# Encoders: one weight quarter per group kept in SBUF, column sums on GpSimd

**Profiler page.** The page is one execution under the profiler, slowest core; times in us unless marked ns, Lnnn a source line. Parts: engine busy times, 40 slices in busy tenths (PEclk is TensorE's granted clock), DMA queues, the critical chain, the costliest instruction groups (busy, mean ns, idle before and its releaser), DMA issues. The chain is left out here.

```text
span 2988.2 us, 31279 instructions
## 1 busy us (share of the span) xinstructions
PE 2664.0 (89%) x11488; PEld 2163.8 (72%) x11488; DVE 2107.3 (71%) x2001; ACT 985.0 (33%) x1248; POOL 1158.0 (39%) x509
## 2 busy tenths in 40 slices
PE   7999899998897988989699999779998699994596
PEld 5888788876775867778588888668886577773474
DVE  6445766798779977586558999895557278888425
ACT  3223322444344444333312222223222333332334
POOL 3010200420544012100047777666664568788100
PEclk9999999999999999999899999789999899997798
DMA  7676866899888998877633333446663633331300
GB/s 293 215 260 208 327 235 232 300 325 392 313 302 333 373 393 297 302 279 266 217 87 90 87 90 110 130 111 175 180 177 113 195 92 99 100 94 43 134 29 0
DMA packets 445036, 597.49 MB, mean 200 GB/s; under 512 B 32706, under 2 KB 303954, under 8 KB 435028
## 3 DMA queue, kind: packets, MB, share of 16 engines
q1 hardware_dynamic: 318532, 467.46, 45.8%
q10 hardware_dynamic: 125296, 127.96, 12.9%
q0 software_dynamic: 1056, 0.08, 0.1%
HBM read 470.58 MB, written 124.78 MB: 199 GB/s over the span
## 5 line engine op out<-in xcount | busy, mean ns | idle before, releaser
L341 ACT ACTIVATE enc_w_hi<-enc_w_a 128x1024 fp32r<-128x1024 f32 x238 | 252.2, 1060 | 610.8 <-DVE enc_w_a L492 464.5
L674 PE MATMUL acc<-moving_hi,enc_w_hi 128*128 128x512 f32 x960 | 384.0, 400 | 63.6 <-DVE enc_w_lo L496 57.0
L622 POOL TENSOR_TENSOR op_a<-op_a,op_b 128x1024 f32<-128x1024 f32 x60 | 170.6, 2864 | 669.8 <-DMA op_b<-enc_h 386.5
L937 PE MATMUL qkv_ps<-moving_hi,s_in 128*128 128x512 f32 x1280 | 400.7, 394 | 26.5 <-DMA s_in<-encoded 26.5
L1182 POOL TENSOR_TENSOR qkv_prod<-q,k 128x2048 f32<-128x2048 f32 x64 | 295.8, 4625 | 330.9 <-ACT k L844 240.1
L674 PE MATMUL acc<-spare_hi,enc_w_hi 128*128 128x512 f32 x944 | 374.3, 396 | 49.6 <-DVE enc_w_lo L496 49.6
L492 DVE TENSOR_TENSOR enc_w_a<-enc_w_a,enc_w_b 128x1024 f32<-128x1024 f32 x170 | 246.7, 1451 | 225.0 <-DMA enc_w_b<-in_w_stream 223.3
L674 PE MATMUL acc<-moving_lo,enc_w_hi 128*128 128x512 f32 x960 | 379.3, 395 | 0.0
L674 PE MATMUL acc<-moving_hi,enc_w_lo 128*128 128x512 f32 x960 | 378.6, 394 | 0.0
L496 DVE TENSOR_TENSOR enc_w_lo<-enc_w_a,enc_w_hi 128x1024 fp32r<-128x1024 f32 x238 | 307.8, 1293 | 92.5 <-ACT enc_w_hi L341 92.4
L674 PE MATMUL acc<-spare_lo,enc_w_hi 128*128 128x512 f32 x944 | 371.4, 393 | 0.0
(11 more groups left out here) (204 smaller groups left out, 4869.7 us busy)
## 6 DMA issues: line engine op xcount, KB each, us to landing
enc_w_a<-in_w_stream SPq DMA_DIRECT2D x238, 512.0 KB, 4.4
enc_w_b<-in_w_stream SPq DMA_DIRECT2D x170, 512.0 KB, 5.7
s_in<-encoded SPq DMA_DIRECT2D x512, 128.0 KB, 2.5
ln_ring<-enc_z SPq DMA_DIRECT2D x128, 256.0 KB, 7.5
attended<-attn_staged ACTq DMA_DIRECT2D x128, 256.0 KB, 2.9
a_in<-attended SPq DMA_DIRECT2D x256, 128.0 KB, 2.2
op_a<-enc_h SPq DMA_DIRECT2D x28, 1024.0 KB, 14.4
op_b<-enc_h SPq DMA_DIRECT2D x20, 1024.0 KB, 16.8
```

Of the source, the lines that this page charges most:

```text
L341: nc.scalar.activation(w_hi[:, t % KS, :, :], w_a[:, t % KS, :, :], ACT.Copy).then_inc(w_hi_made, 1)
L622: nc.gpsimd.tensor_tensor(a[:, 2 * u:2 * u + 2, :], a[:, 2 * u:2 * u + 2, :], b[:, 2 * u:2 * u + 2, :], parts[2]).then_inc(op_summed, 1)
L674: last = nc.tensor.matmul(bank(step, j), a[:, k, j * P:(j + 1) * P], b[:, k, :], start=q == 0 and k == 0 and i == 0, stop=q == 1 and k == ...
L937: last = nc.tensor.matmul(ps[:, g % BANKS, :], s_in[:, x % RING, c, a, :], weights[w][:, c, :], start=start and i == 0, stop=stop and i == ...
```

**Timings so far.**

| what | value |
|---|---|
| median of three executions | 2988.93 us |
| profiled execution, its own time | 2990.24 us |
| its span | 2988.2 us |
| PE / PEld busy | 2664.0 us (89%) / 2163.8 us (72%) |
| DVE / ACT / POOL busy | 2107.3 / 985.0 / 1158.0 us |
| bytes moved | 597.49 MB, mean 200 GB/s |
| weight loads, first quarter | 238 of 512 KB, 4.4 us from issue to landing |
| weight loads, second quarter | 170 of 512 KB, 5.7 us from issue to landing |
| last matmul of the encoders starts | 1450.9 us |

**Computes.**

```python
def enc(W1, b1, g, be, W2, b2):                    # twice: er and ei
    h = gelu(_ln(x @ W1.T + b1, g, be), approximate=False)   # x: 1024 x 2048, W1: 2048 x 2048
    return (h @ W2.T + b2).reshape(Bsz, N, D)                # W2: 2048 x 2048
sr, si = enc(er_...), enc(ei_...)
...  # complex attention over 4 rows, superposition, measurement -> z
h = concatenate([z, r_x], axis=1)
h = maximum(h @ W_top1 + b_top1, 0.0)              # the r_x part of it is a fifth group of columns
h = maximum(h @ W_top2 + b_top2, 0.0)
y = h @ W_top3
```

**Change tried.**

- Each phase gets one weight quarter that all of its products use, (0, 0) in the phases of products 5, 3, 6 and (1, 1) in those of 1, 4, 7, 2. It is loaded once per group, in two halves, into a buffer `kept`, and all sums add from it. The buffer `w_b` for the second quarter is gone. A group takes 7 quarter loads instead of 12. The combinations themselves stay as they were.
- `kept` has one slot per half: its load for the next group waits for the last sum that read the slot.
- Products 3 and 4, which use the kept quarter alone, are split directly from `kept`.
- The ring of high halves goes from four slots to three (`KH`), and ScalarE waits for the sub-step three back before it writes one.
- The layer norm's ring goes from nine slots to seven, and GpSimd adds squares one sub-step earlier.
- The column sums move from VectorE to GpSimd with the same operands and waits.

```diff
--- before.py
+++ after.py
@@ -34,10 +34,10 @@
 
 def encoders(nc, dram, w_stream, x_stream, enc_cols, moving_hi, moving_lo, base):
 
-    KT, BH, KS = IN // P, BATCH // 2, 4
+    KT, BH, KS, KH = IN // P, BATCH // 2, 4, 3
     ADD, SUB = ALU.add, ALU.subtract
-    W_OF = {1: ((0, 0), (1, 1), ADD), 2: ((1, 0), (1, 1), ADD), 3: ((0, 0),), 4: ((1, 1),),
-            5: ((0, 0), (0, 1), ADD), 6: ((1, 0), (0, 0), SUB), 7: ((0, 1), (1, 1), SUB)}
+    KEPT = {0: (0, 0), 1: (1, 1)}
+    W_OF = {1: ((0, 0), ADD), 2: ((1, 0), ADD), 3: (), 4: (), 5: ((0, 1), ADD), 6: ((1, 0), SUB), 7: ((0, 1), SUB)}
     X_OF = {1: ((0, 0), (1, 1), ADD), 2: ((0, 0),), 3: ((0, 1), (1, 1), SUB), 4: ((1, 0), (0, 0), SUB),
             5: ((1, 1),), 6: ((0, 0), (0, 1), ADD), 7: ((1, 0), (1, 1), ADD)}
     FIRST, SECOND = (5, 3, 6), (1, 4, 7, 2)
@@ -92,10 +92,13 @@
         return X_OF[OPS[o][2]] if o < PROJ else ((0, 0),)
 
     def w_loads(t):
-        return sum(len(w_parts(x)[:2]) for x in range(t % KS, t + 1, KS))
+        return sum(len(w_parts(x)) == 2 for x in range(t % KS, t + 1, KS))
 
     def w_sums(t):
-        return sum(len(w_parts(x)) == 3 for x in range(t))
+        return sum(len(w_parts(x)) == 2 for x in range(t))
+
+    def group_starts(t):
+        return t < SUBS and t % 2 == 0 and (t == 0 or STEPS[t // 2][4] != STEPS[t // 2 - 1][4])
 
     def op_loads(o, q):
         return sum(len(x_parts(x)[:2]) for x in range(o % 4, o + 1, 4))
@@ -136,7 +139,7 @@
     def sends(n, kind):
         return n if kind == 2 else n // 2
 
-    LN, LN_RING = 64, 9
+    LN, LN_RING = 64, 7
     LN_BASE = (90, 130)
 
     def ln_at(x):
@@ -181,8 +184,9 @@
         spare_hi, spare_lo = sb("spare_hi", [P, 16, BH], F32R), sb("spare_lo", [P, 16, BH], F32R)
         op_b = [at(f"op_b{u}", [P, 16, BH], (base, where["spare_hi"])[u]) for u in range(2)]
         op_a = [at(f"op_a{u}", [P, 16, BH], (base + 2 * SLOT, where["spare_lo"])[u]) for u in range(2)]
-        w_hi, w_lo = sb("enc_w_hi", [P, KS, 4, 256], F32R), sb("enc_w_lo", [P, KS, 4, 256], F32R)
-        w_b, w_a = at("enc_w_b", [P, KS, 4, 256], where["enc_w_hi"]), at("enc_w_a", [P, KS, 4, 256], where["enc_w_lo"])
+        w_hi, w_lo = sb("enc_w_hi", [P, KH, 4, 256], F32R), sb("enc_w_lo", [P, KS, 4, 256], F32R)
+        w_a = at("enc_w_a", [P, KS, 4, 256], where["enc_w_lo"])
+        kept = sb("enc_w_kept", [P, 2, 4, 256])
         stage = sb("enc_stage", [P, 10, BH])
         sum_i, sum_r = sb("colsum_i", [P, 2, BH]), sb("colsum_r", [P, 2, BH])
         hi_ring = at("enc_hi_ring", [P, 2, BH], where["colsum_r"])
@@ -193,6 +197,7 @@
         stat = ctx.enter_context(nc.psum_tensor("stat", [P, 4, 512], F32))
 
         w_landed = [sem(f"w_landed{i}") for i in range(KS)]
+        kept_landed = [sem("kept_landed0"), sem("kept_landed1")]
         op_landed = [sem(f"op_landed{i}") for i in range(8)]
         w_summed, w_hi_made, w_lo_made, w_used = sem("w_summed"), sem("w_hi_made"), sem("w_lo_made"), sem("w_used")
         op_summed, op_hi_made, op_lo_made = sem("op_summed"), sem("op_hi_made"), sem("op_lo_made")
@@ -251,12 +256,21 @@
         @block.sync
         def _(sp):
             def load_w(t):
-                if t >= KS:
-                    sp.wait_ge(w_used, t - KS + 1)
-                g = STEPS[t // 2][1]
-                for to, (r, k) in zip((w_a, w_b), w_parts(t)[:2]):
-                    sp.dma_start(to[:, t % KS, :, :], w_stream[((g * 2 + r) * 2 + k) * 2 + t % 2, :, :, :]
+                f, g, p, o, n = STEPS[t // 2]
+                if len(w_parts(t)) == 2:
+                    if t >= KS:
+                        sp.wait_ge(w_used, t - KS + 1)
+                    r, k = w_parts(t)[0]
+                    sp.dma_start(w_a[:, t % KS, :, :], w_stream[((g * 2 + r) * 2 + k) * 2 + t % 2, :, :, :]
                                  ).then_inc(w_landed[t % KS], 16)
+
+            def load_kept(n, q):
+
+                f, g = GROUP_AT[n]
+                if n:
+                    sp.wait_ge(w_summed, w_sums(2 * last_step(n - 1) + q) + 1)
+                r, k = KEPT[f % 2]
+                sp.dma_start(kept[:, q, :, :], w_stream[((g * 2 + r) * 2 + k) * 2 + q, :, :, :]).then_inc(kept_landed[q], 16)
 
             def wait_rows(upto):
                 for x in range(upto - LN_RING + 1, upto + 1):
@@ -301,9 +315,13 @@
                         sp.wait_ge(sq_added, squares_before(y + 1) + (y % 16 == 0))
                 sp.dma_start(ring[:, x % LN_RING, :], dram["z"][e, c, half, :, :]).then_inc(ln_moved[x % LN_RING], 16)
 
-            load_op(0, 0), load_w(0), load_op(0, 1), load_w(1), load_op(1, 0), load_w(2)
+            load_op(0, 0), load_kept(0, 0), load_w(0), load_op(0, 1), load_kept(0, 1), load_w(1), load_op(1, 0), load_w(2)
             sp.dma_start(cols[:, :, :, :], enc_cols).then_inc(cols_landed, 16)
             for t in range(SUBS + 2):
+                if t and group_starts(t + 3):
+                    load_kept(STEPS[(t + 3) // 2][4], 0)
+                if t and group_starts(t + 2):
+                    load_kept(STEPS[(t + 2) // 2][4], 1)
                 if t + 3 < SUBS:
                     load_w(t + 3)
                 for o, q in loads(t):
@@ -332,13 +350,15 @@
                 nc.scalar.activation(op_slot(o, q, 1), op_slot(o, q, 0, raw=True), ACT.Copy).then_inc(op_hi_made, 1)
 
             def split_w(t):
-                if len(w_parts(t)) == 3:
+                if t >= KH:
+                    act.wait_ge(w_used, t - KH + 1)
+                if len(w_parts(t)) == 2:
                     act.wait_ge(w_summed, w_sums(t) + 1)
+                    source = w_a[:, t % KS, :, :]
                 else:
-                    act.wait_ge(w_landed[t % KS], 16 * w_loads(t))
-                    if t >= KS:
-                        act.wait_ge(w_used, t - KS + 1)
-                nc.scalar.activation(w_hi[:, t % KS, :, :], w_a[:, t % KS, :, :], ACT.Copy).then_inc(w_hi_made, 1)
+                    act.wait_ge(kept_landed[t % 2], 16 * (STEPS[t // 2][4] + 1))
+                    source = kept[:, t % 2, :, :]
+                nc.scalar.activation(w_hi[:, t % KH, :, :], source, ACT.Copy).then_inc(w_hi_made, 1)
 
             def acc_made(step, j):
                 if j:
@@ -482,18 +502,24 @@
                                         SUB).then_inc(op_lo_made, 1)
 
             def sum_w(t):
-                parts = w_parts(t)
-                if len(parts) < 3:
+                if len(w_parts(t)) < 2:
                     return
                 dve.wait_ge(w_landed[t % KS], 16 * w_loads(t))
+                dve.wait_ge(kept_landed[t % 2], 16 * (STEPS[t // 2][4] + 1))
                 if t >= KS:
                     dve.wait_ge(w_used, t - KS + 1)
                 into = w_a[:, t % KS, :, :]
-                nc.vector.tensor_tensor(into, into, w_b[:, t % KS, :, :], parts[2]).then_inc(w_summed, 1)
+                nc.vector.tensor_tensor(into, into, kept[:, t % 2, :, :], w_parts(t)[1]).then_inc(w_summed, 1)
 
             def split_w(t):
                 dve.wait_ge(w_hi_made, t + 1)
-                nc.vector.tensor_tensor(w_lo[:, t % KS, :, :], w_a[:, t % KS, :, :], w_hi[:, t % KS, :, :].bitcast(F32),
+                if len(w_parts(t)) == 2:
+                    source = w_a[:, t % KS, :, :]
+                else:
+                    if t >= KS:
+                        dve.wait_ge(w_used, t - KS + 1)
+                    source = kept[:, t % 2, :, :]
+                nc.vector.tensor_tensor(w_lo[:, t % KS, :, :], source, w_hi[:, t % KH, :, :].bitcast(F32),
                                         SUB).then_inc(w_lo_made, 1)
 
             def acc_made(step, j):
@@ -542,26 +568,6 @@
                         nc.vector.tensor_tensor(u.bitcast(F32R), u, hi_ring[:, y % 2, :], SUB).then_inc(f_lo, 1)
                         y += 1
 
-            started = set()
-
-            def add_columns(step):
-                f, g, p, o, n = STEPS[step]
-                if layer(g) != "l1":
-                    return
-                at, e = COLSUMS[step], encoder(g)
-                for kind, r, half in EARLY.get(p, ()) + LATE.get(p, ()):
-                    into = colsum(e, half)
-                    dve.wait_ge(drained, DRAINED[step + 1])
-                    if (e, half) not in started:
-                        started.add((e, half))
-                        nc.vector.tensor_tensor(into, unit(n, kind, 0), unit(n, kind, 1), ADD).then_inc(colsummed, 1)
-                        at += 1
-                    else:
-                        for j in range(2):
-                            dve.wait_ge(colsummed, at)
-                            nc.vector.tensor_tensor(into, into, unit(n, kind, j), ADD).then_inc(colsummed, 1)
-                            at += 1
-
             def centre(x):
                 e, rows, half, c = ln_of(x)
                 dve.wait_ge(stats_made, 4 * e + 2 - half)
@@ -589,7 +595,6 @@
                     drain((t - 3) // 2)
```

(27 more changed lines are left out.)

**After the run.** Change in run time: -0.81%.

The kernel after takes 2965.12 us (median of five, 2961.45 to 2966.8) against 2988.93 us before: ratio 0.9919, 95% interval 0.9903 to 0.9936, 24 us faster. The profiled execution after is the fastest of its five (2961.45 us) and the one before took 2990.24 us, so that the two spans, 2959.7 and 2988.2 us, lie 28.5 us apart.

A forecast was written before the change was run, and what follows sets the result against it. TensorE was taken to bound the encoders, idle for 106.6 us on late low halves of weights. 43 us of waits and 5 us of clock gained, 5 us lost to tighter rings: 43 us less, 2946 us, range 2908 to 2978.

The forecast's parts named there:

- fewer weight bytes: Encoders' weight loads: the change removes 170 of 408 loads, 87 MB of the 598 MB moved.
- The step that failed: TensorE's waits for low halves of weight tiles after the first 75 us: half of 85 us, 43 us, goes.
- the start: First 75 us: 21 us of TensorE's 106.6 us of waits for low halves lie here and stay.
- the crowded stretch: 750 to 1125 us: about a sixth of the traffic goes, DMA share falls from 0.92 to near 0.77.
- calm stretch: 1350 to 1450 us: DMA share 0.76 and TensorE never idle, taken to show small waits at such a share.
- The clock: TensorE's granted clock, 0.96 from 750 to 1125 us: some 5 us of the lower clock come back.
- Tighter rings: High-half ring of three slots, layer norm ring of seven, single kept slot per half: give back 5 us.
- the feared waits of SyncE for the kept slot: SyncE's in-order queue holds back weight loads: 5 us lost at each of 13 group changes, 3010 us; slower 0.08.
- VectorE's relief: First two phases: VectorE loses 47 us of column sums where it has slack; GpSimd takes about 110 us, off the path.

**Why the prediction was right in direction and too large in size.**

It forecast 2946 us, 43 us faster; measured were 2965.12 us, 24 us faster (ratio 0.9919, 0.9903 to 0.9936), inside the range of 2908 to 2978 us. The range was 70 us wide, and the forecast itself promised 19 us more than came.

**The main cause: fewer weight bytes.** With the second weight quarter's loads thinned from 512 KB to 128 KB in the kernel before, and the same instructions on every engine, the kernel took 2965.74 us against 2989.75 us; with the full change except for the column sums it took 2960.94 us. The column sums moved alone gave 2992.55 us. So the 24 us come from the bytes that are gone, as predicted, and in sum none of them from relieving VectorE, also as predicted. (The 170 loads that are gone are 89 MB, not the 87 MB of the prediction; nothing hangs on it.)

**Where the encoders got shorter.** Their idle time on TensorE fell from 113.2 to 91.6 us and their last matmul moved from 1450.9 to 1426.6 us. The attention stage's first wait for stored rows became 4.1 us shorter too (22.3 to 18.2 us), which the prediction did not have.

**The step that failed** was the size of one term. Of the 85 us that TensorE waited for low halves of the weights after the start, the prediction took half, 43 us, to go. 25 us went (106.6 to 81.8 us of waits for a low half), and 22 us of all idle time. The reasoning was that the crowded stretch from 750 to 1125 us would see its DMA share fall from 0.92 to near 0.77, and that in a calm stretch with such a share (1350 to 1450 us, 0.76) TensorE did not idle. The share did fall to 0.77, but TensorE still idled for 43 us there (45 us before), and the two middle phases of the encoders took 369.5 us instead of 364.8 us. The calm stretch was no model for the crowded one: no change of phase falls in it, so that GpSimd was busy for 0.0 us of its 100 us and VectorE for 66 us, against 320 of 375 us.

**What held the rest** are the start, 21 us, which the prediction had set apart, and the changes of phase, about 59 us of the remaining 91.6 us of idle time. At the changes GpSimd adds new operands, 128x1024 at a time, while VectorE has to sum and split weights and split the operands. At the change near 1100 us VectorE worked without a gap, and its 128x1024 addition took 3.4 us instead of 1.2 us where it started while GpSimd was adding. With GpSimd's operand additions cut to 64 columns and all transfers kept, the kernel took 2912.49 us, 53 us less than after the change, and the idle time fell to 52.9 us. Some 11 us of that came at the start, where the first operands are added too. With the operands' second loads thinned to a quarter instead, it took 2944.79 us, 20 us less. So bytes still count at these places, and GpSimd's additions more than twice as much as the bytes that were cut. The two gains may overlap and can't be added. How much of the 53 us is VectorE's slowing, and how much the time that GpSimd's additions take themselves, stays open.

VectorE's losses have a fixed size: 3.40 less 1.22 us and 4.50 less 2.28 us are both 2.2 us, about the 2.3 us of one GpSimd addition (two ran in 4.68 us). The Trainium skill, in "SBUF — State Buffer", section "SBUF: two separate sides", says that a VectorE instruction with two SBUF inputs and a GpSimd one that reads SBUF exclude each other for a whole instruction, and that the one which starts first goes first. The trace agrees: the losses are one GpSimd addition long, and the VectorE addition that began 0.11 us ahead of GpSimd's kept its 1.23 us.

**The clock.** 5 us of the lower clock were to come back. The encoders' last matmul moved by 24.3 us and their idle time fell by 21.6 us, so at most 2.7 us came back: the granted clock from 750 to 1125 us was 0.95 after and 0.96 before. In the kernel with GpSimd's additions cut, the last matmul moved by 51.1 us against the kernel after for 38.7 us less idle time. The other 12.4 us are time in which TensorE works, and most of it is the lower level of the clock. In the kernel after, behind a gap of 7.18 us, the first matmul shows 0.79 us and the next six 0.63 us instead of 0.39 us, and they start 0.43 us apart instead of 0.23 us. 125 of the 5712 matmuls are longer than 0.5 us there (136 before the change), and 84 with the additions cut: 41 fewer, at 0.2 us each some 8 us, an estimate.

**Tighter rings**, counted at 5 us of loss, showed none, and neither did the feared waits of SyncE for the kept slot, which exist (149.7 us in 32 waits in the queue): the kernel with the old rings and thinned loads and the one with the tight rings and all of the change but the column sums took 0.9924 and 0.9908 of the kernel before, intervals overlapping. As the second also moves fewer bytes, a loss of some 3 us, an estimate by proportion of the bytes, could hide in it. The two terms of 5 us, clock and rings, cancelled in the forecast's sum, so that neither moved it.

**VectorE's relief** was taken as 47 us, off the path. In sum it gave nothing, but it was on the path: in the profiled executions, with the sums moved, 624 matmuls at the end of the second phase took 8 us less, and the 144 behind them, at the change of phase, 8 us more, because GpSimd's last column sums (9.95 us) ran ahead of an operand addition for which TensorE then stood idle for 5.96 us. So the crowded stretch lost by the moved sums what the stretch ahead of it gained. The relief was also smaller than its 51 us of additions: moved alone, the column sums took 29 us from VectorE's busy time, and its other additions became longer.

**What to carry to other kernels.**

When a traffic cut is priced by a calm stretch with the same DMA share, look at every other column of the two stretches first: an engine that is idle in one and busy in the other can be what makes the difference. Price the removal of a wait by what stands directly behind it; here the weights came earlier, but 91.6 of 113.2 us of idle time stayed, and 38.7 us of that went only when GpSimd's operand additions were cut. Moving additions from VectorE to GpSimd isn't free even where both have slack: look at what stands behind them in GpSimd's program order, count the instructions that will overlap, and keep GpSimd's two-input additions away from moments in which VectorE sets the pace. Compare stretches by the work done in them, matmul by matmul, and not by the clock alone: a change that is neutral in sum can gain 8 us in one and lose them in the next.

**What the runs showed of the hardware.**

- VectorE additions with both inputs in SBUF against GpSimd additions of 128x1024 float32: 1.22 us alone and 3.35 to 3.40 us at 128x1024 when GpSimd is already adding, 2.28 and 4.50 us at 128x2048. The added time is 2.2 us at both sizes.
- VectorE's two operations that read PSUM and SBUF took 1.40 us together in the middle of a GpSimd addition (at 1105.61 us in the kernel after), as they did beside no GpSimd addition in the kernel with those cut.
- GpSimd is slowed as well: two of its 128x1024 additions took 4.68 us beside an idle VectorE and 6.25 to 7.65 us beside a busy one, by the profile's spans.
